# A GNN layer with a mixture feed-forward: all exponents in one batch, and a new order of the work around tiles 7 to 10

## The chip, the core and the metric

The kernel runs on one core of a Trainium2 chip. It has five engines with a queue each: TensorE (PE, matmuls), VectorE (DVE), ScalarE (ACT), GpSimd (POOL) and SyncE (SP, which issues most DMAs). An engine takes its instructions in order, and engines wait for each other on semaphores. The metric is the device time of one execution in microseconds, as a median over runs.

## What is computed

```python
def gnn(x, adj, ...):                       # on layernorm(x); 1354 tokens of 256
    mask = (adj > 0); deg = mask.sum(1)
    agg = mask @ x / max(deg, 1)
    combined = concat([x @ W_self + b_self, agg @ W_nb + b_nb])
    return relu(combined @ W_comb + b_comb)

def ffn(x, ...):                            # on layernorm(x); 128 experts
    distances = norm(x[:, None] - positions[None])
    interactions = scales / (distances + 0.1)
    attn = softmax(interactions)            # over the experts
    out = einsum('tn,td,nde->te', attn, x, value_weight)
    return out @ out_W.T + out_b

x = x + gnn(layernorm(x), ...)
x = x + ffn(layernorm(x), ...)
```

Nearly all the arithmetic is the einsum: each token times each of 128 matrices of 256 by 256, weighted by the softmax.

## The kernel before

The 1354 tokens lie in 11 tiles of 128 (tile 10 has 74). The program is written out by hand, engine by engine, with explicit semaphores; no scheduler reorders it. The order in the text is the order in each queue.

**The first stage** (some 80 us) makes the graph layer. Its last loop, `for s in range(TILES)`, runs on all engines, one tile a pass: PE aggregates tile s (`agg`); DVE adds it and takes its moments; ACT takes the square root (`deviation`), DVE inverts it (`rstd`, `shift`, semaphore `scale2`), and ACT writes the normalised tile (`norm`). PE transposes that (`turn_tile`), ACT copies the transpose twice (`turned_tokens`, lines 659 and 661; semaphore `xT2_hi`), and PE multiplies it with the positions (`cross_products`, lines 1169 to 1179). ACT turns the products into distances (`distances`: relu on line 672, square root on 675, and for tiles 9 and 10 an addition on 679). DVE makes the interactions and each token's peak (`interactions`, lines 979 to 981).

**The softmax** ends with ACT: it negates the peaks (`negate`, line 687), takes the exponents with their sums (`exponent`, 697), DVE inverts the sums (`invert_total`, 973), and ACT scales (`weights`, 703, semaphore `attn_made`). ACT takes square roots and exponents from different function tables; the instruction that changes the table is ACT_TABLE_LOAD in the trace. Before, the exponents stand in three places: tiles 0 to 4 at the pass s = 9, tiles 5 to 8 after the distances of tile 10, and tiles 9 and 10 later. There are three loads in this stretch: to the exponents at s = 9, back to the square root for tile 10, and to the exponents again.

**The second stage** is the einsum, in 64 chunks of 2 experts. Tiles 0 to 2 are "plain" (`plain_products`, 6 matmuls of 512 columns, lines 1194 to 1196, into PSUM bank 7). Tiles 3 to 10 form four pairs, "sets" q = 0 to 3 (`set_products`, 7 blocks of 3 matmuls of 256 columns, lines 1213 to 1215), in a scheme with 7 products for 8. ACT scales the plain results by the weights (`scale_plain`, line 710; the first time `first_plain`), and DVE adds a set's results with their weights in four instructions (`add_set`, lines 952 and 953). A set's PSUM columns are shared with the set two before it. So PE waits for DVE twice in each set: before the first block until the set before last is added (`set_added`), and before the last block, j = 6, until three of the four instructions on the last set are done (`set_rear`).

The chunks 0 and 1 are the **ramp**, eight sets written out (`RAMP`, `ramp_set`), numbered here from 0: set 0 is computed inside the pass s = 9 (`first_set`), set 1 around the cross products of tiles 9 and 10, and sets 2 to 7 after them with the plain products between. Ramp set n of DVE waits for `set_done` (PE) and for the weights of both tiles of its pair, counted in the order `WEIGHED = (3, 4, 5, 6, 0, 7, 8, 1, 9, 10, 2)`. Set 2 is the first that needs the second chunk's matrices, split in a high and a low part: ACT makes the high ones (`high_raw(1)`, line 579, `high_mix(1)`, line 583), POOL the low ones (`low_raw`, `low_mix`, line 413; semaphore `v_made`). After the ramp a loop runs over the other chunks.

Of the kernel before, what the change touches and what calls it, by code (L numbers as in the profile page):

```python
# [63 lines left out]
def gnn_ffn(nc, x, adj, W_self, b_self, W_nb, b_nb, W_comb, b_comb,  # L64
# [22 lines left out]
    with ctx:  # L87
# [483 lines left out]
        def _(act):  # L571
# [112 lines left out]
            def negate(a, b):  # L684
                r = rows(b - 1)
                act.wait_ge(inter, b)
                nc.scalar.activation(neg_max[0:r, a:b], peak[0:r, a:b], ACT.Copy, scale=-1.0).then_inc(negated, 1)
                act.wait_ge(negated, (5, 9, 10, 11).index(b) + 1)

            def exponents(a, b):  # L690
                negate(a, b)
                for t in range(a, b):
                    exponent(t)
# [6 lines left out]
            def weights(t):  # L700
                r = rows(t)
                act.wait_ge(total_inv, t + 1)
                nc.scalar.activation(attn[0:r, t], attn[0:r, t], ACT.Copy, scale=total[0:r, t:t + 1])\
                  .then_inc(attn_made, 1)
# [14 lines left out]
            for s in range(TILES):  # L719
# [26 lines left out]
                elif s == 9:  # L746
# [3 lines left out]
                    negate(0, 5)  # L750
                    exponent(0)
                    norm()
                    for t in range(1, 5):
                        exponent(t)
                else:
                    deviation()
                    distances(8)
                    turned_tokens(9)
                    norm()

            for t in (3, 4):
                weights(t)
            distances(9)
            turned_tokens(LAST)
            act.wait_ge(v_in[1], 16)
            act.wait_ge(agg, TILES)
            high_raw(1)
            distances(10)
            act.wait_ge(v_mixed, 2)
            high_mix(1)  # L770
            exponents(5, 9)
            for t in (5, 6, 0):
                weights(t)
            first_plain(0)
            for t in (7, 8, 1):
                weights(t)
            high_mixed_tokens(SETS - 2)
            exponents(9, 10)
            exponents(10, 11)
# [80 lines left out]
        def _(dve):  # L860
# [109 lines left out]
            def invert_total(t):  # L970
                r = rows(t)
                dve.wait_ge(exped, t + 1)
# [13 lines left out]
            for s in range(TILES):  # L986
# [17 lines left out]
                if s >= 8:  # L1004
                    interactions(s - 3)
                if s == LAST:
                    for t in range(5):
                        invert_total(t)
# [4 lines left out]
                if 3 <= s < 8:  # L1013
# [13 lines left out]
            for n in range(2, 8):  # L1027
# [50 lines left out]
        def _(pe):  # L1078
# [300 lines left out]
```

## Time and profile before

| | |
|---|---|
| median of 3 runs | 1020.0 us (1019.64 to 1022.17) |
| the profiled execution | 1021.55 us, of which the span of the core is 1019.8 us |
| PE busy | 1003.8 us, 98% of the span |
| DVE busy | 908.0 us, 89% |
| ACT busy | 357.1 us, 35% |
| POOL busy | 771.3 us, 76% |
| mean granted clock of PE | 0.995 of full speed |

The span is the time in which the profile sees instructions; what is left of the execution lies around it. Busy shares are averages over the whole span, and most of that is the loop. The change touches some 30 us between the two stages, so only the rows of that stretch say what it is worth. "Granted clock" is the share of TensorE's full speed that the chip gave it.

### The profile page before, as it was taken

What the parts mean: (1) busy time and instruction counts of PE and PEld (TensorE: products, weight loads), DVE (VectorE), ACT (ScalarE), POOL (GpSimd) and SP (SyncE); (2) the same over time, 40 slices, a digit from 0 to 9 for tenths busy, and PEclk for the clock granted to TensorE, in tenths of its full rate; (3) what the DMA queues carried; (4) which work ended last, traced back from release to release, by engine and by line L of the source; (5) the groups of instructions that cost most, each with busy time, mean ns of one, the idle gap of its engine ahead of it and who ended that gap; (6) DMA issues with size and microseconds to landing.
All of it is one profiled execution on the core that took longest, in us unless ns stands there. A gap on an engine that the chain in (4) does not pass through costs nothing.

```text
span 1019.8 us, 20546 instructions
## 1 busy us (share of the span) xinstructions
PE 1003.8 (98%) x7200; PEld 939.1 (92%) x7200; DVE 908.0 (89%) x1271; ACT 357.1 (35%) x755; POOL 771.3 (76%) x674
## 2 busy tenths in 40 slices
PE   9997999999999999999999999999999999999997
PEld 7896899999999999999999999999999999999996
DVE  5888899999999999999999999999999999999996
ACT  3667433332333323333223333233332333323322
POOL 3446797777877778777788777887778877778764
PEclk9998999999999999999999999999999999999999
DMA  7410110111111111101111011110111111111001
GB/s 248 164 65 1 27 57 23 39 41 41 41 26 36 41 41 41 38 23 41 41 41 41 21 41 41 41 41 22 40 41 41 41 23 38 41 41 41 21 1 56
DMA packets 23573, 45.66 MB, mean 45 GB/s; under 512 B 1830, under 2 KB 5306, under 8 KB 23556
## 3 DMA queue, kind: packets, MB, share of 16 engines
q1 hardware_dynamic: 22980, 44.39, 14.1%
q10 hardware_dynamic: 576, 1.05, 0.4%
q8 instruction: 10, 0.16, 0.1%
q14 instruction: 7, 0.06, 0.0%
HBM read 44.05 MB, written 1.39 MB: 45 GB/s over the span
## 4 chain that ended last, share of the span: by engine, by line
PE 93%; DVE 4%; ACT 1%; DMA 0%; issue 0%; ACTq 0%; DVEq 0%
PE ps L1213 21%; PE ps L1215 20%; PE ps L1214 20%; PE ps L1195 9%; PE ps L1194 9%; PE ps L1196 9%; PE ps L1345 1%; DVE attn L980 1%; DVE normed L953 1%; PE ps L1154 1%; PE ps L1156 1%; DVE mask L924 1%; PE ps L1155 1%; DMA early<-in_L_gnn_W_nb_dram 0%; PE ps L1102 0%
## 5 line engine op out<-in xcount | busy, mean ns | idle before, releaser
L953 DVE SCALAR_TENSOR_TENSOR skip<-ps,attn_cur,skip 128x640 f32<-128x640 f32 x496 | 404.2, 878 | 37.6 <-PE ps L1215 37.6
L953 DVE SCALAR_TENSOR_TENSOR normed<-ps,attn_cur,normed 128x640 f32<-128x640 f32 x496 | 399.4, 876 | 37.7 <-PE ps L1215 37.7
L710 ACT ACTIVATE adj_sb<-ps,attn_cur 128x256 f32<-128x256 f32 x374 | 157.0, 471 | 599.4 <-PE ps L1196 590.1
L417 POOL TENSOR_TENSOR early<-early,adj_sb 128x512 f32<-128x512 f32 x189 | 232.7, 1232 | 164.2 <-ACT adj_sb L710 164.2
L1213 PE MATMUL ps<-y_hi,t_hi 128*128 128x256 f32 x896 | 252.4, 282 | 1.1 <-DVE skip L953 0.5
L1213 PE MATMUL ps<-v_hi,t_hi 128*128 128x256 f32 x896 | 252.6, 282 | 0.8 <-ACT attn L672 0.5
L1215 PE MATMUL ps<-y_hi,t_lo 128*128 128x256 f32 x896 | 251.9, 281 | 0.0
L1214 PE MATMUL ps<-v_lo,t_hi 128*128 128x256 f32 x896 | 251.6, 281 | 0.0
L1215 PE MATMUL ps<-v_hi,t_lo 128*128 128x256 f32 x896 | 251.4, 281 | 0.0
L1214 PE MATMUL ps<-y_lo,t_hi 128*128 128x256 f32 x896 | 251.2, 280 | 0.0
L1213 PEld LDWEIGHTS ps<-v_hi,t_hi 128*128 128x128 f32 x896 | 169.0, 189 | 7.4 <-ACT attn L672 0.9
L1213 PEld LDWEIGHTS ps<-y_hi,t_hi 128*128 128x128 f32 x896 | 168.4, 188 | 7.8 <-POOL y_lo L413 0.8
L1214 PEld LDWEIGHTS ps<-v_lo,t_hi 128*128 128x128 f32 x896 | 169.0, 189 | 5.5
L1214 PEld LDWEIGHTS ps<-y_lo,t_hi 128*128 128x128 f32 x896 | 168.7, 188 | 5.4
L1215 PEld LDWEIGHTS ps<-y_hi,t_lo 128*128 128x128 f32 x896 | 169.4, 189 | 0.0
L1215 PEld LDWEIGHTS ps<-v_hi,t_lo 128*128 128x128 f32 x896 | 169.2, 189 | 0.0
L405 POOL TENSOR_TENSOR y_lo<-v_raw,y_hi 128x1024 fp32r<-128x1024 f32 (+1 forms) x33 | 78.3, 2375 | 2.9 <-ACT y_hi L579 2.9
L413 POOL TENSOR_TENSOR v_lo<-v_mix,v_hi 128x1024 fp32r<-128x1024 f32 x32 | 77.2, 2411 | 3.3 <-ACT v_hi L583 3.3
L405 POOL TENSOR_TENSOR v_lo<-v_raw,v_hi 128x1024 fp32r<-128x1024 f32 x32 | 77.4, 2420 | 1.4 <-ACT v_hi L579 1.4
L413 POOL TENSOR_TENSOR y_lo<-v_mix,y_hi 128x1024 fp32r<-128x1024 f32 (+1 forms) x33 | 78.4, 2376 | 0.0
L1195 PE MATMUL ps<-v_lo,t_hi 128*128 128x512 f32 x192 | 76.5, 399 | 0.0
L1194 PE MATMUL ps<-v_hi,t_hi 128*128 128x512 f32 x192 | 76.2, 397 | 0.0
(160 smaller groups left out, 1373.8 us busy)
## 6 DMA issues: line engine op xcount, KB each, us to landing
v_raw<-_L_ffn_value_weight_dram SPq DMA_DIRECT2D x64, 512.0 KB, 3.6
adj_sb<-in_adj_dram SPq DMA_DIRECT2D x10, 677.0 KB, 5.5
x_sb<-in_x_dram SPq DMA_DIRECT2D x2, 512.0 KB, 6.4
out_dram<-b_rep SPq DMA_DIRECT2D x6, 128.0 KB, 1.7
early<-in_L_gnn_W_comb_dram ACTq DMA_DIRECT2D x2, 256.0 KB, 6.6
adj_sb<-in_adj_dram SPq DMA_DIRECT2D x1, 391.4 KB
early<-in_L_gnn_W_self_dram ACTq DMA_DIRECT2D x1, 256.0 KB, 3.4
early<-in_L_gnn_W_nb_dram ACTq DMA_DIRECT2D x1, 256.0 KB, 5.0
```

The lines of the kernel that those rows point to most:

```text
L405: nc.gpsimd.tensor_tensor(v_lo[b][:, 0:4, e].rearrange("p j n c -> p n j c"), v_raw[:, b, e].rearrange("p n (j c) -> p n j c", j=4), v_hi[ ...
L413: last = nc.gpsimd.tensor_tensor(v_lo[b][:, hi], v_mix[:, at], v_hi[b][:, hi].bitcast(F32), ALU.subtract)
L417: return nc.gpsimd.tensor_tensor(plain_acc[:, t], plain_acc[:, t], scaled[t], ALU.add)
L710: last = nc.scalar.activation(to[:, e].rearrange("p (j c) -> p j c", j=2), src[:, e], ACT.Copy, scale=cols(e))
L924: nc.vector.tensor_scalar(mask[0:r, i % 2, 0:T], adj_sb[0:r, i % ADJ_RING, :], 0.0, None, ALU.is_gt)\
L953: return nc.vector.scalar_tensor_tensor(a, five_at(q, h, e, r), scalar(r, t, e), a, ALU.mult, ALU.add)
L1194: nc.tensor.matmul(dst, hi, vh, start=(k == 0), stop=False)
L1195: nc.tensor.matmul(dst, hi, vl, start=False, stop=False)
L1196: last = nc.tensor.matmul(dst, lo, vh, start=False, stop=(k == K - 1))
L1213: nc.tensor.matmul(dst, hi, vh, start=True, stop=False)
L1214: nc.tensor.matmul(dst, hi, vl, start=False, stop=False)
L1215: last = nc.tensor.matmul(dst, lo, vh, start=False, stop=True)
```

## The change

On ACT the exponents of tiles 0 to 4 leave the pass s = 9, and no exponent is taken before the distances of tile 10 are done. Behind them one `negate` takes the peaks of tiles 0 to 8, and the exponents follow in the order of `WEIGHED`: those of tiles 3 to 6 with their weights, then 0, 7, 8, 1, then 9, 10, 2. The weights of tiles 3 and 4, which stood ahead of the distances of tile 9, now stand behind four exponents. `high_raw(1)` moves ahead of the distances of tile 8, `high_mix(1)` ahead of the distances of tile 10, and `deviation` of tile 10 behind the distances of tile 8 and the copies of tile 9.

On DVE the scaling of tile 10 (`rstd`, `shift`) goes ahead of tile 7's interactions; ramp set 0 goes from behind tile 8's interactions to behind all interactions and the first four inverted sums. On PE the plain products of tile 0 go ahead of the last three blocks of ramp set 1; for that they wait for ten distances (`dist2`), since bank 7 held the transposes of odd tiles.

```diff
-                act.wait_ge(negated, (5, 9, 10, 11).index(b) + 1)
+                act.wait_ge(negated, (9, 10, 11).index(b) + 1)
...
             def weights(t):
                 r = rows(t)
-                act.wait_ge(total_inv, t + 1)
+                act.wait_ge(total_inv, WEIGHED.index(t) + 1)
...
                     deviation()
                     turned_tokens(8)
                     distances(7)
-                    negate(0, 5)
-                    exponent(0)
                     norm()
-                    for t in range(1, 5):
-                        exponent(t)
                 else:
-                    deviation()
+                    act.wait_ge(v_in[1], 16)
+                    act.wait_ge(agg, TILES)
+                    high_raw(1)
                     distances(8)
                     turned_tokens(9)
+                    deviation()
                     norm()
 
-            for t in (3, 4):
-                weights(t)
             distances(9)
             turned_tokens(LAST)
-            act.wait_ge(v_in[1], 16)
-            act.wait_ge(agg, TILES)
-            high_raw(1)
-            distances(10)
             act.wait_ge(v_mixed, 2)
             high_mix(1)
-            exponents(5, 9)
-            for t in (5, 6, 0):
+            distances(10)
+            negate(0, 9)
+            for t in (3, 4, 5, 6):
+                exponent(t)
+            for t in (3, 4, 5, 6):
                 weights(t)
+            for t in (0, 7, 8, 1):
+                exponent(t)
+            high_mixed_tokens(SETS - 2)
+            negate(9, 10)
+            exponent(9)
+            negate(10, 11)
+            exponent(10)
+            exponent(2)
+            weights(0)
             first_plain(0)
             for t in (7, 8, 1):
                 weights(t)
-            high_mixed_tokens(SETS - 2)
-            exponents(9, 10)
-            exponents(10, 11)
             first_plain(1)
...
-                if s >= 8:
+                if s in (8, 9):
                     interactions(s - 3)
-                if s == LAST:
-                    for t in range(5):
-                        invert_total(t)
...
-                if 3 <= s < 8:
+                if 3 <= s < 8 or s == LAST:
                     interactions(s - 3)
...
-            interactions(8)
+            for t in (8, 9, 10):
+                interactions(t)
+            for t in (3, 4, 5, 6):
+                invert_total(t)
             ramp_set(0)
-            interactions(9)
-            interactions(10)
-            for t in range(5, 9):
+            for t in (0, 7, 8, 1):
                 invert_total(t)
             ramp_set(1)
-            for t in range(9, TILES):
+            for t in (9, 10, 2):
                 invert_total(t)
...
+            pe.wait_ge(dist2, LAST)
+            plain_products(0, 0)
             pe.wait_ge(dist2, TILES)
             set_products(1, 0, 1, range(4, 7))
 
-            plain_products(0, 0)
             ramp_set(2, 1, 0)
```

ACT, the passes s = 9 and s = 10, before. Lines 672 and 675 are the distances of tile 7 and then of tile 8, 697 the exponents, 728 the normalised tiles 9 and 10, 659 and 661 the copies of tile 9's transpose.

```order
L672 ACTIVATE attn<-ps,z_norm 128x128
L675 ACTIVATE attn<-attn 128x128
L687 ACTIVATE neg_max<-peak 128x5
L697 ACT_TABLE_LOAD
L697 ACTIVATE attn,total<-attn,neg_max 128x128
L728 ACTIVATE normed<-x_sb,shift,rstd 128x256
L697 ACTIVATE attn,total<-attn,neg_max 128x128 x4
L724 ACT_TABLE_LOAD
L724 ACTIVATE std<-mv,eps 74x1
L672 ACTIVATE attn<-ps,z_norm 128x128
L675 ACTIVATE attn<-attn 128x128
L659 ACTIVATE early<-ps 128x256
```

The same place now, where line 723 is `norm`, 719 `deviation` and 579 `high_raw(1)`.

```order
L675 ACTIVATE attn<-attn 128x128
L723 ACTIVATE normed<-x_sb,shift,rstd 128x256
L579 ACTIVATE y_hi<-v_raw 128x2x4x128
L672 ACTIVATE attn<-ps,z_norm 128x128
L675 ACTIVATE attn<-attn 128x128
L659 ACTIVATE early<-ps 128x256
L661 ACTIVATE t_hi<-ps 128x256
L719 ACTIVATE std<-mv,eps 74x1
L723 ACTIVATE normed<-x_sb,shift,rstd 74x256
```

Between the distances of tiles 7 and 8 two table loads and five exponents are gone, and one copy of 1024 columns has come in.

DVE, behind the last pass, before. Lines 979 to 981 are interactions (of tile 8, then 9), 952 and 953 the four instructions of ramp set 0.

```order
L979 TENSOR_SCALAR attn<-attn 128x128 [waits dist]
L980 RECIPROCAL attn<-attn 128x128 [waits dve_step]
L981 ISA attn,peak<-attn,scales_bc 128x128 [waits dve_step]
L981 ISA peak 128x1
L952 TENSOR_SCALAR skip<-ps,attn 128x640 [waits set_done,attn_made]
L952 TENSOR_SCALAR skip<-ps,attn 128x640
L953 SCALAR_TENSOR_TENSOR skip<-ps,attn,skip 128x640 [waits set_half] x2
L980 RECIPROCAL attn<-attn 128x128 [waits dist]
```

And now, from the interactions of tile 10 (74 rows) on; 970 inverts the sums.

```order
L977 RECIPROCAL attn<-attn 74x128 [waits dist]
L978 ISA attn,peak<-attn,scales_bc 74x128 [waits dve_step]
L978 ISA peak 74x1
L970 RECIPROCAL total<-total 128x1 [waits exped] x4
L949 TENSOR_SCALAR skip<-ps,attn 128x640 [waits set_done,attn_made]
L949 TENSOR_SCALAR skip<-ps,attn 128x640
L950 SCALAR_TENSOR_TENSOR skip<-ps,attn,skip 128x640 [waits set_half] x2
L970 RECIPROCAL total<-total 128x1 [waits exped] x4
```

Ramp set 0 stands behind tile 10's interactions and behind four sums that wait for exponents.

PE now, from the cross products of tile 10 to the start of ramp set 2 (every third row of a block is like the first; 1191 to 1193 are the plain products, 1210 to 1212 the sets).

```order
L1176 MATMUL ps<-posT,early 74x128 x2
L1191 MATMUL ps<-v_hi,t_hi 128x512 [waits dist2]
...
L1210 MATMUL ps<-v_hi,t_hi 128x256 [waits dist2]
...
L1210 MATMUL ps<-v_hi,t_hi 128x256 [waits set_rear]
L1211 MATMUL ps<-v_lo,t_hi 128x256
L1212 MATMUL ps<-v_hi,t_lo 128x256
L1210 MATMUL ps<-y_hi,t_hi 128x256 [waits xT2_lo,set_added,pair_made,v_made]
```

Before, the six plain products stood between the block that waits for `set_rear` and the first block of ramp set 2; the two waits now stand one block apart.

## Rows read from the trace of the kernel before

**Rows 1.** The page's chain of work that ended last, shares by engine.

```profile
PE 93%; DVE 4%; ACT 1%; DMA 0%; issue 0%; ACTq 0%; DVEq 0%
```

**Rows 2.** Windows: stretch, length, busy (instructions) per engine, granted clock, DMA share, GB/s.

```profile
89.70:92.00 2.30, 0.05 (x1) 0.00 (x0) 0.76 (x5) 2.26 (x7) 0.00 (x0) 1.00 0.00 0
92.50:102.50 10.00, 8.13 (x28) 6.12 (x29) 7.45 (x18) 8.74 (x26) 6.60 (x7) 0.50 0.00 1
102.50:103.00 0.50, 0.50 (x5) 0.50 (x5) 0.50 (x1) 0.41 (x2) 0.00 (x0) 0.76 0.00 0
130.00:144.00 14.00, 14.00 (x103) 13.19 (x102) 12.73 (x17) 5.47 (x10) 13.68 (x12) 1.00 0.15 37
```

**Rows 3.** Timeline of PE: start, duration, instruction, idle time before it and its releaser.

```profile
38.50 0.66 PE L1258 MATMUL ps<-posT_sq,ones 128*128 128x128 f32 x4
...
92.09 0.32 PE L1169 MATMUL ps<-pos_norm,shares 64*128 64x128 f32 x1 [2.34 <-ACT t_hi L661]
...
95.20 0.38 PE L1169 MATMUL ps<-pos_norm,shares 64*74 64x128 f32 x1 [1.32 <-ACT t_hi L661]
...
97.16 0.58 PE L1213 MATMUL ps<-v_hi,t_hi 128*128 128x256 f32 x1 [0.51 <-ACT attn L672]
...
98.18 0.41 PE L1214 MATMUL ps<-v_lo,t_hi 128*128 128x256 f32 x1
98.39 0.41 PE L1215 MATMUL ps<-v_hi,t_lo 128*128 128x256 f32 x1
...
102.05 0.58 PE L1213 MATMUL ps<-y_hi,t_hi 128*128 128x256 f32 x1
...
106.33 0.28 PE L1213 MATMUL ps<-y_hi,t_hi 128*128 128x256 f32 x1
...
110.99 0.28 PE L1213 MATMUL ps<-v_hi,t_hi 128*128 128x256 f32 x1
...
114.89 0.28 PE L1213 MATMUL ps<-v_hi,t_hi 128*128 128x256 f32 x1
```

**Rows 4.** Timeline of ACT around the exponents.

```profile
87.16 0.59 ACT L728 ACTIVATE normed<-x_sb,shift,rstd 128x256 f32<-128x256 f32 x1
...
89.31 1.28 ACT L724 ACT_TABLE_LOAD   x1
...
90.80 0.35 ACT L672 ACTIVATE attn<-ps,z_norm 128x128 f32<-128x128 f32 x1
...
93.55 0.37 ACT L672 ACTIVATE attn<-ps,z_norm 128x128 f32<-128x128 f32 x1 [0.45 <-PE ps L1179]
...
96.74 0.36 ACT L672 ACTIVATE attn<-ps,z_norm 74x128 f32<-74x128 f32 x1 [0.65 <-PE ps L1179]
...
97.70 1.04 ACT L583 ACTIVATE y_hi<-v_mix 128x1024 fp32r<-128x1024 f32 x1
98.64 0.19 ACT L687 ACTIVATE neg_max<-peak 128x4 f32<-128x4 f32 x1
...
100.15 0.40 ACT L697 ACTIVATE attn<-attn,neg_max 128x128 f32<-128x128 f32 x1
...
101.70 0.97 ACT L703 ACTIVATE attn<-attn,total 128x128 f32<-128x128 f32 x3
```

**Rows 5.** Timeline of DVE: tile 9's shift, tile 8's interactions, ramp sets 0 and 1.

```profile
85.84 0.21 DVE L1011 SCALAR_TENSOR_TENSOR shift<-mv,rstd 128x1 f32<-128x1 f32 x1
...
91.52 0.23 DVE L979 TENSOR_SCALAR attn<-attn 128x128 f32<-128x128 f32 x1 [0.24 <-ACT attn L675]
...
93.14 1.68 DVE L952 TENSOR_SCALAR skip<-ps,attn 128x640 f32<-128x640 f32 x2
...
102.42 1.68 DVE L952 TENSOR_SCALAR skip<-ps,attn 128x640 f32<-128x640 f32 x2 [0.42 <-ACT attn L703]
...
105.66 0.17 DVE L973 RECIPROCAL total<-total 128x1 f32<-128x1 f32 x1
```

**Rows 6.** Timeline of POOL: the low parts of the second chunk's mixed matrices.

```profile
99.40 2.60 POOL L413 TENSOR_TENSOR y_lo<-v_mix,y_hi 128x512 fp32r<-128x512 f32 x2
```

More of the change, by code:

```diff
@@ L687, in negate @@
                 nc.scalar.activation(neg_max[0:r, a:b], peak[0:r, a:b], ACT.Copy, scale=-1.0).then_inc(negated, 1)
-                act.wait_ge(negated, (5, 9, 10, 11).index(b) + 1)
-            def exponents(a, b):
-                negate(a, b)
-                for t in range(a, b):
-                    exponent(t)
+                act.wait_ge(negated, (9, 10, 11).index(b) + 1)
             def exponent(t):
@@ L749, in _ @@
                     distances(7)
-                    negate(0, 5)
-                    exponent(0)
                     norm()
-                    for t in range(1, 5):
-                        exponent(t)
-                else:
-                    deviation()
+                else:
+                    act.wait_ge(v_in[1], 16)
+                    act.wait_ge(agg, TILES)
+                    high_raw(1)
                     distances(8)
                     turned_tokens(9)
+                    deviation()
                     norm()
-            for t in (3, 4):
-                weights(t)
             distances(9)
             turned_tokens(LAST)
-            act.wait_ge(v_in[1], 16)
-            act.wait_ge(agg, TILES)
-            high_raw(1)
-            distances(10)
             act.wait_ge(v_mixed, 2)
             high_mix(1)
-            exponents(5, 9)
-            for t in (5, 6, 0):
-                weights(t)
+            distances(10)
[3 more added lines that the diff above has]
+            for t in (3, 4, 5, 6):
+                weights(t)
+            for t in (0, 7, 8, 1):
[7 more added lines that the diff above has]
+            weights(0)
             first_plain(0)
@@ L971, in invert_total @@
                 r = rows(t)
-                dve.wait_ge(exped, t + 1)
+                dve.wait_ge(exped, WEIGHED.index(t) + 1)
                 nc.vector.reciprocal(total[0:r, t:t + 1], total[0:r, t:t + 1]).then_inc(total_inv, 1)
@@ L1016, in _ @@
                     make_mask(s + 4)
-            interactions(8)
+            for t in (8, 9, 10):
+                interactions(t)
+            for t in (3, 4, 5, 6):
+                invert_total(t)
             ramp_set(0)
-            interactions(9)
-            interactions(10)
-            for t in range(5, 9):
+            for t in (0, 7, 8, 1):
                 invert_total(t)
             ramp_set(1)
-            for t in range(9, TILES):
+            for t in (9, 10, 2):
                 invert_total(t)
-            for n in range(2, 8):
+            ramp_set(2)
+            ramp_set(3)
+            for n in range(4, 8):
                 ramp_set(n)
```

## The prediction

> **What bounds the kernel now.** Three views, in this order. First the chain of work that ended last: it is TensorE for 93% of the span [rows 1], and in a stretch of the loop PE is busy all of the 14 us [rows 2]. So nothing is won by making another engine faster there, and nothing makes up for lost time either: whatever moment PE enters the loop at, the end moves with it. The change lies ahead of the loop, so the second view is PE's timeline between the two stages [rows 3]. PE waits 2.34 us for the copy of tile 9's transpose (until 92.09), 1.32 us for that of tile 10 (until 95.20) and 0.51 us for tile 10's distances (until 97.16). It then runs without a hole worth naming to 106.33. Third, ACT's timeline shows why tile 9's copy is late: a table load for the exponents (one of three here, the row shows the second), five exponents and a load back stand ahead of it [rows 4]. The windows add the clock: PE does next to nothing from 89.7 to 92.0, the granted clock is half from 92.5 to 102.5, and it comes back within the next half microsecond [rows 2].
>
> The mark by which I measure is the start of ramp set 3, at 106.33 [rows 3]: from there PE has the same work in the same order in both kernels. In the kernel before, ramp set 2 begins at 102.05, just behind POOL's low parts, which end at 99.40 + 2.60 = 102.00 [rows 3, 6]. DVE's adds of set 0 were long done: they begin at 93.14 [rows 5].
>
> **The change part by part.**
>
> *Tile 9's normalisation.* DVE has its shift at 85.84 + 0.21 = 86.05 [rows 5], but ACT writes the tile at 87.16 [rows 4], behind a load and an exponent. Now it follows DVE directly, at about 86.08: 1.1 us earlier.
>
> *Tile 9's cross products.* Behind the normalised tile (0.59) comes `high_raw(1)`, new here. Its like, `high_mix(1)` with the same 1024 columns, keeps ACT 0.94 us (97.70 to 98.64) [rows 4]. So the distances of tile 8 start at 86.08 + 0.59 + 0.94 = 87.61, before at 90.80. From there to tile 9's cross products it was 92.09 - 90.80 = 1.29 [rows 3, 4]; they start at 88.90, 3.2 us earlier. PE's hole of 2.34 us is all but gone: its four blocks of set 1 end about 1.1 us earlier as well.
>
> *Tile 10's cross products and distances.* From cross products to distances it took 1.54 at half clock (95.20 to 96.74). At full clock, four such passes take 0.66 with the clock at 1.00 [rows 3], and I estimate 1.05 for the whole. From tile 9's distances to tile 10's cross products it was 95.20 - 93.55 = 1.65. Tile 9 then has its distances at 88.90 + 1.05 to 1.46 (what it was, partly at half clock), say 90.15; tile 10 its cross products at 91.80 and its distances at 92.85 to 93.35, say 93.1 (before 96.74). The scaling of tile 10, now ahead of tile 7's interactions, fits in between: before, from ACT's deviation (89.31 + 1.28 = 90.59) to DVE's next piece (91.52) it was 0.93 [rows 4, 5].
>
> *The batch.* From tile 10's distances to ACT's next instruction 0.96 (96.74 to 97.70). From `negate` to the first exponent, load included, 1.51 (98.64 to 100.15). Four exponents, 1.55 (to 101.70) [rows 4]. From the first weight to DVE's start with two of them 0.72 (101.70 to 102.42) [rows 5]. The sum is 93.1 + 0.96 + 1.51 + 1.55 + 0.72 = 97.84 for ramp set 0 on DVE, which began at 93.14: it is the one thing that gets later, by 4.7 us. The `negate` at 94.06 needs the interactions of tiles 7 and 8: they start at about 88.7 + 0.93 = 89.6 and take 1.62 each (91.52 to 93.14), so they are done by 92.9. DVE does not hold it up.
>
> *The new wait.* PE's last block of set 1 waits for three of DVE's four adds, ramp set 2 for all four. Four take 3.24 (102.42 to 105.66) [rows 5]. So the last block starts at 97.84 + 2.43 and a little, 100.35, and ramp set 2 at about 101.15 instead of 102.05: 0.9 us earlier. The halves of the two cross-product ranges give 100.7 to 101.6. Behind the waiting block on PE's queue stands everything else; the wait is not covered, since PE has only tile 0's plain products and two blocks left: 18 passes of 256 columns' worth, under 4 us at half clock (0.21 each, 98.18 to 98.39 [rows 3]), from about 93.1. So PE idles from 97 at the latest to 100.35, over 3 us, more than the 2.34 us after which the clock fell in this trace.
>
> *POOL.* `high_raw(1)` and `high_mix(1)` come earlier by 4 us and more, so POOL's low parts, which set the 102.05, are due near 96 and no longer last. What was won here is what the new wait takes.
>
> *The clock.* A ramp set with its plain products takes 114.89 - 110.99 = 3.90 us at full clock [rows 3], and at half 0.213 x (21 + 2 x 6) = 7.0. In the kernel before, PE resumed at 97.16 and the clock was back at about 102.7 (0.76 on average from 102.5 to 103.0 [rows 2]), 5.6 us later. Most of that slow stretch lay on work that ended before POOL was ready; ramp set 2 paid only 4.28 instead of 3.90 for it. Now PE resumes at 100.35, and the slow stretch lies on ramp set 2. With the same 5.6 us it lasts to 105.95: 4.8 of the 7.0 us, 69% of the set, are done by then, the rest takes 0.31 x 3.90 = 1.2, and ramp set 3 starts at 107.2 instead of 106.33, **0.85 us later**. The bounds are a set at full clock, 101.15 + 3.90 = 105.05 (1.3 earlier), and at half clock to its end, 108.15 (1.8 later). I take the one case that the trace shows, since the idle time before it is of the same kind and longer.
>
> On the clock, the Trainium skill ("TensorE: Matmul & The Clock Gate", "HAM oscillation — how this bites in real kernels") speaks against such a change: where each block of matmuls is followed by a long enough wait, each next block starts at half clock. By that the saved wait at 92 is worth less than it looks, since the wait at 97 to 100 brings the slow clock back; this trace agrees for the one long hole that it has.
>
> *What costs nothing.* The tails of the softmax (tiles 0, 7, 8, 1, 9, 10, 2) stay ahead of who needs them: DVE's set 1 needs tiles 5 and 6 alone, done with the first batch. The plain products of tile 1 wait for ACT's `first_plain(0)`, now behind five more exponents and a copy; that is due about when PE would be ready at full clock, and before it at half.
>
> **The sum.** Against the profiled execution's span of 1019.8: -0.9 for the start of ramp set 2, +1.75 for its length (101.15 to 107.2, 6.05 us, against 4.28), together +0.85, so 1020.65. That execution took 1021.55, 1.55 more than the median of the runs; I add the difference to the median: 1020.0 + 0.8 = **1020.8 us**.
>
> **The rivals.**
>
> *The clock comes back early, or stays* (0.17). For it: the holes at 92 and 95 shrink, and the slow stretch need not last 5.6 us. Against it: over 3 us of idle time just before. Ramp set 2 then ends up to 1.3 us earlier than before: 1018.7.
>
> *The table loads come off the end* (0.08). Two of three loads of 1.28 [rows 4] are gone; if ACT's chain alone set the start of ramp set 2, that would be 2.6 us: 1017.4. Against it: the start was POOL's, and DVE's set 0 moves the other way. The Trainium skill has this as a rule: "ScalarE: Activation LUTs", "Table sets: the hidden batching unit", says to do all of one function set before switching, and "What ACT_TABLE_LOAD costs" gives about 2.66 us for a switch, a drain included. By that figure it would be 5.3 us and 1014.7; the trace, with 1.51 from `negate` to the first exponent, shows no such drain. I give 0.02 of the 0.08 to a gain of that size.
>
> *The slow clock lasts through ramp set 3* (0.07). This is the other side. If the waits of PE for DVE in sets 2 and 3 keep the clock at half, set 3 with its plain products takes 7.0 instead of 4.66 (106.33 to 110.99 [rows 3]), 2.3 on top of 1.8: 1024.2. It passes the bound of 3.06 us (0.3%, about what a measurement of this kernel can tell from no change) once the clock stays at half to about 112, twice as long after the resumption as before. Against it: at half clock PE is slower than DVE, so those waits vanish.
>
> *The batch starts late* (0.08). POOL's low parts move beside the interactions on DVE; if they slow each other, `negate` waits for tile 8. It has 1.2 us to spare; beyond that each microsecond goes to the end, together some 1.8 to 2.6: 1021.8 to 1022.6.
>
> **How the numbers follow.** The forecast has 0.60, with a range of its own from 1019.7 to 1021.8 (the clock one to two microseconds earlier, or not before set 2 ends). The early clock adds 1018.7 below and the late batch 1022.5 above; that leaves out the two outer rivals, 0.15, and a little of the late batch. So 1018.7 to 1022.5. Faster by over 0.3% (under 1016.9): 0.03, the larger gain of the loads and a little more. Slower by over 0.3% (above 1023.1): 0.08, the lasting slow clock and the tail of the late batch. Within: 0.89.
>
> **What would show it.** In the trace after: one table load between the distances of tile 10 and the first exponent, none before it; cross products of tiles 9 and 10 near 88.9 and 91.8; ramp set 0 on DVE near 97.8; a hole of PE of 3 us or more before the last block of set 1, ended by DVE; ramp set 2 from about 101.15, at half clock for most of its length; ramp set 3 near 107.2. The prediction is wrong if DVE's set 0 starts before 96.5 or after 99, if PE has no such hole, or if the clock is at full through ramp set 2.

## The result: slower by 4.2 us, and the profile after

| | before | after |
|---|---|---|
| median | 1021.37 us (6 runs, 1019.64 to 1022.36) | 1025.62 us (6 runs, 1024.54 to 1026.63) |
| ratio | | 1.0041, 95% interval 1.0030 to 1.0052 |
| span of the profiled execution | 1019.8 us | 1022.8 us |

The forecast was 0.8 us slower; it is 4.2 us slower, above the range. Two lines of the page after, the busy times with their shares of the span and the chain that ended last (as [rows 1]):

```profile
PE 1002.4 (98%) x7200; PEld 938.5 (92%) x7200; DVE 911.7 (89%) x1271; ACT 354.5 (35%) x752; POOL 771.1 (75%) x674
...
PE 91%; DVE 6%; ACT 1%; DMA 1%; issue 1%; SPq 0%; DVEq 0%; ACTq 0%
```

DVE has gained two points in the chain and 3.7 us of busy time (908.0 before), though it has the same work to do. One instruction accounts for it: it takes 4.8 us more than its equals. The timeline of DVE after, from tile 9's shift on (start, duration, instruction, idle time before it and its releaser):

```profile
84.67 0.21 DVE L1005 SCALAR_TENSOR_TENSOR shift<-mv,rstd 128x1 f32<-128x1 f32 x1
...
88.35 0.21 DVE L976 TENSOR_SCALAR attn<-attn 128x128 f32<-128x128 f32 x1
88.60 0.95 DVE L977 RECIPROCAL attn<-attn 128x128 f32<-128x128 f32 x1
89.58 5.11 DVE L978 CUSTOM_DVE_ANT_0 attn<-attn,scales_bc 128x128 f32<-128x128 f32 x1
...
95.86 0.29 DVE L978 CUSTOM_DVE_ANT_0 attn<-attn,scales_bc 128x128 f32<-128x128 f32 x1
...
99.99 0.88 DVE L949 TENSOR_SCALAR skip<-ps,attn 128x640 f32<-128x640 f32 x1 [0.42 <-ACT attn L698]
```

Line 978 multiplies a tile's inverted distances with the scales and takes the largest. It takes 0.29 us for tile 8 (95.86) and 5.11 us for tile 7 (89.58). What POOL did meanwhile, in its timeline:

```profile
88.53 0.34 POOL L469 TENSOR_SCALAR z_norm<-mv,rstd 74x1 f32<-74x1 f32 x1
88.83 2.52 POOL L405 TENSOR_TENSOR y_lo<-v_raw,y_hi 128x512 fp32r<-128x512 f32 x2
91.30 0.73 POOL L439 TENSOR_TENSOR t_lo<-early,t_hi 128x256 fp32r<-128x256 f32 x1
91.99 2.56 POOL L413 TENSOR_TENSOR y_lo<-v_mix,y_hi 128x512 fp32r<-128x512 f32 x2
```

These are the low parts of the second chunk, which the change's earlier copies let start at 88.83 instead of 96.17. There is no gap between them, and the run ends at 94.55; DVE's instruction ends at 94.69, 0.14 us later. ACT and PE show what waits behind it. ACT:

```profile
84.92 0.60 ACT L723 ACTIVATE normed<-x_sb,shift,rstd 128x256 f32<-128x256 f32 x1 [0.72 <-DVE shift L1005]
...
86.37 0.34 ACT L672 ACTIVATE attn<-ps,z_norm 128x128 f32<-128x128 f32 x1
...
91.99 0.36 ACT L672 ACTIVATE attn<-ps,z_norm 74x128 f32<-74x128 f32 x1 [0.50 <-PE ps L1176]
...
96.20 0.21 ACT L687 ACTIVATE neg_max<-peak 128x9 f32<-128x9 f32 x1 [3.17 <-DVE peak L978]
96.43 1.28 ACT L692 ACT_TABLE_LOAD   x1
97.72 0.40 ACT L692 ACTIVATE attn<-attn,neg_max 128x128 f32<-128x128 f32 x1
```

PE, with the cross products of tiles 9 and 10, the last block of set 1, the beginnings of ramp sets 2 and 3, and a later wait for DVE's adds (128.47) that recurs at the same point of PE's order in the other traces:

```profile
87.66 0.32 PE L1166 MATMUL ps<-pos_norm,shares 64*128 64x128 f32 x1
...
90.59 0.28 PE L1166 MATMUL ps<-pos_norm,shares 64*74 64x128 f32 x1 [0.98 <-ACT t_hi L661]
...
102.51 0.58 PE L1210 MATMUL ps<-v_hi,t_hi 128*128 128x256 f32 x1 [7.36 <-DVE skip L950]
...
103.39 0.55 PE L1210 MATMUL ps<-y_hi,t_hi 128*128 128x256 f32 x1
...
109.40 0.28 PE L1210 MATMUL ps<-y_hi,t_hi 128*128 128x256 f32 x1
...
128.47 0.39 PE L1210 MATMUL ps<-y_hi,t_hi 128*128 128x256 f32 x1 [0.51 <-DVE normed L950]
```

`negate` waits 3.17 us for the peaks of tile 8, and PE 7.36 us for set 0's adds. All this stands 1.17 us earlier than the kernel before on the clock of the trace, since the first stage, in which nothing was changed, ended earlier in this execution: tile 9's shift ends at 84.88, before at 86.05 [rows 5]. (It lies between 84.9 and 86.05 in the traces that follow, too, except in a_split, which lengthens the first stage.) So the shift's end is the zero from which I compare. The start of ramp set 3 lies 20.28 us behind it before [rows 3], and 24.52 after: **4.24 us later**. The medians differ by as much; the spans of these two executions differ by 3.0, which is the 4.24 less the 1.17 from the first stage.

### The profile page after: what moved, and what is told of

It reads as the page before. It is cut to its first block, busy times and chain, and to the rows that moved or that the text cites. A ratio compares the mean times of both kernels' runs of the same rounds, so it can differ in the third digit from the quotient of the medians.

```text
span 1022.8 us, 20543 instructions
## 1 busy us (share of the span) xinstructions
PE 1002.4 (98%) x7200; PEld 938.5 (92%) x7200; DVE 911.7 (89%) x1271; ACT 354.5 (35%) x752; POOL 771.1 (75%) x674
## 4 chain that ended last, share of the span: by engine, by line
PE 91%; DVE 6%; ACT 1%; DMA 1%; issue 1%; SPq 0%; DVEq 0%; ACTq 0%
PE ps L1210 21%; PE ps L1212 20%; PE ps L1211 20%; PE ps L1192 9%; PE ps L1191 9%; PE ps L1193 9%; DVE attn L977 1%; DMA b_cols<-in_L_gnn_b_nb_dram 1%; DVE attn L978 1%; PE ps L1343 1%; PE ps L1151 1%; DVE normed L950 1%; PE ps L1153 1%; PE ps L1152 0%; DVE mask L921 0%
```

## The experiments

Two theories. **A**: POOL's run of low parts, now beside the interactions on DVE, holds up a DVE instruction that reads two tensors from SBUF. **B**: the loss lies in the changed order itself, tile 10's scaling ahead of tile 7's interactions, or the batch behind tile 10's distances.

### a_wait: POOL starts its run only when all interactions are done

```diff
+            pool.wait_ge(inter, TILES)
             pool.wait_ge(v_hi_raw, 2)
             low_raw(1, 2)
```

> The changed kernel, with POOL's low parts of the second chunk (low_raw(1) and what follows) held back until all eleven interactions are made; nothing else differs. Theory A (the two-input instruction of tile 7's interactions cannot get at its data while POOL runs without a gap; that is the 5.11 us): the instruction takes about 0.3 us, the negation of the nine peaks starts about 8.0 us after tile 9's shift instead of 11.3, ramp set 3 about 21 us after it instead of 24.5, and the time is 3 us and more below the changed kernel, within 0.2% of the kernel before. Theory B (the late batch comes from the order on VectorE, tile 10's scaling ahead of tile 7's interactions, or from the batch itself): the instruction may be short, but the time stays within 1 us of the changed kernel, since POOL's low parts now end later.

1022.39 us, ratio 1.0011 (1.0002 to 1.0020). DVE's timeline, the shift and the scaling of tiles 7 and 8:

```profile
85.23 0.21 DVE L1006 SCALAR_TENSOR_TENSOR shift<-mv,rstd 128x1 f32<-128x1 f32 x1
...
90.15 0.29 DVE L979 CUSTOM_DVE_ANT_0 attn<-attn,scales_bc 128x128 f32<-128x128 f32 x1
...
91.61 0.29 DVE L979 CUSTOM_DVE_ANT_0 attn<-attn,scales_bc 128x128 f32<-128x128 f32 x1
```

And PE's, the same places as above:

```profile
99.38 0.58 PE L1211 MATMUL ps<-v_hi,t_hi 128*128 128x256 f32 x1 [5.24 <-DVE skip L951]
...
100.31 0.58 PE L1211 MATMUL ps<-y_hi,t_hi 128*128 128x256 f32 x1
...
106.00 0.28 PE L1211 MATMUL ps<-y_hi,t_hi 128*128 128x256 f32 x1
...
125.07 0.38 PE L1211 MATMUL ps<-y_hi,t_hi 128*128 128x256 f32 x1 [0.51 <-DVE normed L951]
```

Both take 0.29. Ramp set 2 begins 14.87 us behind the shift; the forecast had 15.10 (101.15 less 86.05), the kernel before has 16.00. With everything else of the change in place, 3.2 us of the loss are gone, and what is left, 0.8 us in the medians (the interval: 0.2 to 2.0), is what the prediction said of the whole change. In this one trace less is left: ramp set 3 starts 20.56 us behind the shift (106.00 less 85.44), 0.28 later than before. The granted clock is 0.50 for only 4.7 us here after PE resumes (99.38 to about 104.1), against 5.6 before, so the match with the forecast's 0.8 is in part luck (more on this below).

### a_dve: tile 7's interactions ahead of tile 10's scaling again

```diff
-                if s in (8, 9):
+                if s >= 8:
                     interactions(s - 3)
...
-                if 3 <= s < 8 or s == LAST:
+                if 3 <= s < 8:
                     interactions(s - 3)
```

> The changed kernel with tile 7's interactions ahead of tile 10's scaling again, as before; nothing else differs. Theory A: tile 7's instruction now runs before POOL begins its low parts and takes 0.3 us, but tile 8's meets them and is held until they end, so the negation still starts about 11 us after tile 9's shift and the time is within 1 us of the changed kernel. Theory B: the negation starts about 8 us after the shift, and the time falls by 3 us.

1024.62 us, ratio 1.0034 (1.0022 to 1.0046): the loss stays. Tile 7 now gets through in 0.65, and tile 8 is caught in its place:

```profile
88.03 0.65 DVE L978 CUSTOM_DVE_ANT_0 attn<-attn,scales_bc 128x128 f32<-128x128 f32 x1
...
90.10 5.12 DVE L978 CUSTOM_DVE_ANT_0 attn<-attn,scales_bc 128x128 f32<-128x128 f32 x1
```

It ends at 95.22, 0.15 behind POOL's run (92.50 + 2.57 = 95.07 there). Theory B is out as far as the order on DVE goes, and a_wait takes the batch out as the main cause: with it in place, at most 2.0 us are left.

### a_split: the reduction taken out of the instruction

```diff
-                nc.vector.tensor_tensor_reduce(out=attn[0:r, t], in0=attn[0:r, t], in1=scales_bc[0:r, :], scale=1.0,
-                                               scalar=LOWEST, op0=ALU.mult, op1=ALU.max,
-                                               accum_out=peak[0:r, t:t + 1]).then_inc(inter, 1)
+                then(nc.vector.tensor_tensor(attn[0:r, t], attn[0:r, t], scales_bc[0:r, :], ALU.mult))
+                nc.vector.tensor_reduce(peak[0:r, t:t + 1], attn[0:r, t], op=ALU.max, axis=mybir.AxisListType.X).then_inc(inter, 1)
```

> The changed kernel, with the reduction instruction of the interactions (product and maximum in one) split into a product of two tensors and a maximum of one. Theory A, for any VectorE instruction with two SBUF tensors: the product of tile 7 takes the 4 to 5 us now, and the maximum 0.2. If instead only the reduction instruction is held, the product takes 0.2 to 0.7, and the negation starts about 8.5 us after tile 9's shift.

DVE has tile 6's product and reduction first and tile 7's behind them; the POOL line is one that ran beside tile 6's reduction.

```profile
87.94 0.28 DVE L979 TENSOR_REDUCE peak<-attn 128x1 f32<-128x128 f32 x1
...
93.36 5.12 DVE L978 TENSOR_TENSOR attn<-attn,scales_bc 128x128 f32<-128x128 f32 x1
98.52 0.29 DVE L979 TENSOR_REDUCE peak<-attn 128x1 f32<-128x128 f32 x1
```

```profile
87.71 0.51 POOL L426 TENSOR_TENSOR early<-early 128x128 f32<-128x128 f32 x1
```

Tile 7's product with its two inputs takes 5.12 us, to 98.48, 0.15 behind the end of POOL's run (98.33). Its reduction comes when that run is over, so it says nothing; but tile 6's reduction, with one input, stood beside POOL's L426 (87.71 to 88.22) and took 0.28. (1029.29 us in a single run; the split lengthens every tile's interactions, so that time is not compared.)

### a_gap, a_gap2, a_gap0: where POOL's run has a gap

In a_gap POOL waits for its own result behind each of the first two low parts, in a_gap2 behind the second alone, and in a_gap0 before the first alone:

```diff
+            pool.wait_ge(z_norm_made, TILES)
             pool.wait_ge(v_hi_raw, 2)
-            low_raw(1, 2)
+            then(low_raw(1, 2))
```

The first line is a_gap0's, the last one a_gap2's (`then` waits for the instruction that it is given).

> The changed kernel, with POOL waiting for each of the two instructions of low_raw(1) to end before it issues the next, as it does in mix_experts; nothing else differs. Theory A with a passage at any gap of POOL: tile 7's instruction ends behind the first of them, after 0.5 to 0.7 us instead of 5.1, and the time is 3 us below the changed kernel. If it still takes over 4 us, a short gap is not enough, and what lets it through is an idle POOL.

> The changed kernel with one gap in POOL's run: behind the second of the two first low parts POOL waits for its own result before tile 10's low part. Theory A (DVE gets in at the first gap of POOL's run, and not before): tile 7's scaling, which comes about 0.7 us into the first low part, is let in when the second ends, so it takes 1.8 to 2.2 us instead of 5.11; negate about 0.3 us late, 1023 us (1022 to 1024). Rival (the hold goes to the end of the whole run or is set by its length): 4.5 to 5.2 us and 1025 us or more.

> The changed kernel with a gap ahead of POOL's run alone (POOL waits for its own norm of tile 10 before the first low part), none inside it. It asks why, in the kernel before and with the copies late, where POOL's run began after an idle stretch, an instruction of DVE got in at an end of a POOL instruction without a gap. Theory A1 (what counts is the run from the first low part on): tile 7's scaling is held about 5 us as in the changed kernel, 1025.5 us. A2 (what counts is whether the first low part follows another POOL instruction without a gap): it is let in at the first end, 0.5 to 0.8 us, and 1022 to 1023 us.

| | scaling of tile 7 | time | ratio |
|---|---|---|---|
| after | 5.11 us | 1025.62 us | 1.0041 (1.0030 to 1.0052) |
| a_gap | 0.68 us | 1022.63 us | 1.0011 (1.0002 to 1.0020) |
| a_gap2 | 1.92 us | 1022.61 us | 1.0014 (1.0005 to 1.0024) |
| a_gap0 | 0.78 us | 1021.89 us, a single run | |
| a_gap0_timed (the same) | 0.81 us | 1023.07 us | 1.0019 (1.0009 to 1.0028) |

In a_gap2 DVE gets in at the first gap and not before: POOL's second low part ends at 89.28 + 2.52 = 91.80, DVE's instruction at 91.95. The surprise is a_gap0, so it was run a second time, timed:

> The same kernel as a_gap0 (one wait of POOL ahead of its run), timed in rounds beside the kernel before, since a_gap0 was one look. If the wait ahead of the run is what lets DVE in: tile 7's scaling under 1 us again and 1022.5 us (1022 to 1023.2), as with a gap inside the run. If that look was chance: about 5 us for that instruction and 1025.5 us.

DVE and POOL in the second of the two runs:

```profile
89.89 0.81 DVE L979 CUSTOM_DVE_ANT_0 attn<-attn,scales_bc 128x128 f32<-128x128 f32 x1
...
90.63 1.31 DVE L977 TENSOR_SCALAR attn<-attn 128x128 f32<-128x128 f32 x1
```

```profile
88.84 0.34 POOL L469 TENSOR_SCALAR z_norm<-mv,rstd 74x1 f32<-74x1 f32 x1
89.26 2.60 POOL L405 TENSOR_TENSOR y_lo<-v_raw,y_hi 128x512 fp32r<-128x512 f32 x2
```

Between POOL's norm of tile 10 (to 89.18) and the first low part there are now 0.08 us; in the kernel after, the one starts before the other's record ends (88.83 against 88.87). The run itself has no gap in it, and still DVE gets in at the ends of POOL's instructions: 90.70 lies 0.14 behind the end of the first of the two low parts (half of their 2.60), 91.94 lies 0.08 behind the second's (91.86). So theory A as I first held it, that DVE gets in at gaps of the run alone, is too simple: A2, written down as the other way, came true twice.

### a_parts: the same run in shorter instructions

Each of the second chunk's low parts in four instructions instead of two:

```diff
-            low_raw(1, 2)
+            for e in (slice(0, 1), slice(1, 2)):
+                for j in (0, 2):
+                    nc.gpsimd.tensor_tensor(v_lo[1][:, j:j + 2, e].rearrange("p j n c -> p n j c"),
+                                            v_raw[:, 1, e, j * P:(j + 2) * P].rearrange("p n (j c) -> p n j c", j=2),
+                                            v_hi[1][:, j:j + 2, e].bitcast(F32).rearrange("p j n c -> p n j c"),
+                                            ALU.subtract)
...
-            low_mix(1, 2)
+            low_mix(1, 4)
```

> The changed kernel with POOL's low parts of the second chunk cut in four instructions each instead of two, half as long, still back to back. Theory A (DVE gets in only where POOL's run has a gap): tile 7's scaling is held to the end of the run, about 5 us, negate about 3.3 us late as in the changed kernel, 1025.5 us (1024.5 to 1027). Rival (DVE gets in at an end of a POOL instruction, and the long ones were only few): it is let in within 1.5 us, negate at most 1.2 us late, 1022 to 1023.5 us.

1025.46 us (a single run), and the instruction of DVE and POOL's run:

```profile
90.40 5.68 DVE L983 CUSTOM_DVE_ANT_0 attn<-attn,scales_bc 128x128 f32<-128x128 f32 x1
```

```profile
89.65 2.80 POOL L476 TENSOR_TENSOR y_lo<-v_raw,y_hi 128x256 fp32r<-128x256 f32 x4
92.39 0.75 POOL L439 TENSOR_TENSOR t_lo<-early,t_hi 128x256 fp32r<-128x256 f32 x1
93.08 2.85 POOL L413 TENSOR_TENSOR y_lo<-v_mix,y_hi 128x256 fp32r<-128x256 f32 x4
```

Held past the ends of seven instructions, to 96.08, 0.15 behind the run's end at 95.93. Shorter instructions don't help.

### a_late and b_copies: the copies' place

a_late is the changed kernel with `high_raw(1)` and `high_mix(1)` back at their old places; b_copies is the kernel before with them at the new ones. In both, the `deviation` of tile 10 moves with them. What moves in both (a_late in this direction, b_copies in the other):

```diff
                 else:
-                    act.wait_ge(v_in[1], 16)
-                    act.wait_ge(agg, TILES)
-                    high_raw(1)
+                    deviation()
                     distances(8)
                     turned_tokens(9)
-                    deviation()
                     norm()
...
             turned_tokens(LAST)
-            act.wait_ge(v_mixed, 2)
-            high_mix(1)
+            act.wait_ge(v_in[1], 16)
+            act.wait_ge(agg, TILES)
+            high_raw(1)
             distances(10)
+            act.wait_ge(v_mixed, 2)
+            high_mix(1)
```

> The changed kernel with that one part undone: the two copies of the second chunk's high parts behind tile 10's turned tokens, as in the kernel before, and everything else as changed. POOL's run then starts about 3 us later and meets not tile 7's but tile 9's interactions, which in the changed order stand ahead of the first inverses. Theory A: tile 7's and 8's scaling 0.3 to 1.2 us each, tile 9's held about 5 us, first weights and ramp set 0 on DVE about 3.5 to 4 us later than in a_wait (11.4 us behind tile 9's shift there), 1025.5 us (1024 to 1027.5). Rival (only tile 7's interactions could be held, since negate waits for them): all interactions under 1.3 us, 1022 to 1023.5 us.

1022.82 us, ratio 1.0015 (1.0005 to 1.0024). I had expected tile 9's scaling to be caught; it came at 91.68, 0.41 us before POOL's run began (92.09), and only tile 10's met it, in the third of the five instructions. It was let in at that one's end, after 0.76 us:

```profile
91.68 0.29 DVE L978 CUSTOM_DVE_ANT_0 attn<-attn,scales_bc 128x128 f32<-128x128 f32 x1
...
94.72 0.76 DVE L978 CUSTOM_DVE_ANT_0 attn<-attn,scales_bc 74x128 f32<-74x128 f32 x1
```

The time still says what was asked: undoing this part takes the loss from 4.2 us to 1.5 by the ratios, so within the changed order the copies' place is what costs most of it.

> The kernel before, with one part of the change alone: ACT's two copies of the second chunk's high parts where the change puts them, so that POOL's low parts start early, against tile 8's interactions. Theory A: tile 8's scaling of the interactions is held 4.5 to 5.2 us on DVE until POOL's gapless run has ended, ramp set 0 on DVE starts 4 us later than in the kernel before (91.5 us there); but the low parts are ready 4 us or more earlier, and they ended the wait ahead of ramp set 2 there, so the time moves little: 1020.5 us (1019 to 1023). Rival (the hold comes only with the new order of exponents): no interaction over 1.2 us, 1018 to 1020 us.

1022.27 us, ratio 1.0003 (0.9994 to 1.0012). In the kernel before, the early copies cost nothing that can be measured, but not for the reason that I gave: tile 8's scaling took 1.91 us (94.50 to 96.41, 0.15 behind the end of POOL's second low part), not 4.5 to 5.2. (Ramp set 0 began on DVE at 96.34, and in the kernel before at 93.14 [rows 5], not at 91.5 as I wrote.) POOL's next piece waits for ACT's copy of tile 10's transpose, which ended at 96.05, only 0.2 us ahead of that low part's end; in the kernel after it was 0.8 us ahead (90.54 and 91.35).

### v_fast, v_fast2: what the batch costs without the hold

If PE's 5.24 us in a_wait are the wait for tile 10's distances and the batch, then exponents of tiles 3 and 4 that don't wait for tile 10's square root give them back. v_fast does that (with POOL waiting for tile 8's interactions):

```diff
             turned_tokens(LAST)
+            negate(0, 7)
+            for t in (3, 4):
+                exponent(t)
+            relu(LAST)
+            for t in (3, 4):
+                weights(t)
             act.wait_ge(v_mixed, 2)
             high_mix(1)
-            distances(10)
-            negate(0, 9)
...
+            roots(LAST)
+            negate(7, 9)
```

> The changed kernel with POOL's first low part waiting for tile 8's interactions, and with the exponents of tiles 3 and 4 (then 5, 6 and 0) ahead of the square root of tile 10: its Relu alone stays early, its root comes behind the first plain scaling, with one table load more each way (1.28 us each). DVE does ramp sets 0 and 1 ahead of the interactions of tiles 9 and 10. Theory A (the loss was a hold on DVE by POOL's gapless run; what is left is the wait of TensorE for the first ramp set): no interaction over 1.2 us, first exponent about 7.2 us behind tile 9's shift (9.1 in a_wait), ramp set 2 about 12.6 behind it (14.9 in a_wait, 16.0 in the kernel before), TensorE's wait ahead of the last block of set 1 about 3 us instead of 5.24, and 1019.5 us (1018.3 to 1021). Rival (the batch behind tile 10 is not what set the pace, the low parts or the added table loads are): ramp set 2 no earlier than in a_wait, 1022 to 1024 us.

1022.38 us, ratio 1.0010 (1.0001 to 1.0019): the early gain came (ramp set 2 at 97.45, 12.4 us behind the shift) and was lost again before the last block of ramp set 3:

```profile
106.95 0.39 PE L1226 MATMUL ps<-y_hi,t_hi 128*128 128x256 f32 x1 [3.22 <-DVE skip L963]
```

On DVE the interactions of tiles 9 and 10 stood ahead of ramp set 2's adds. v_fast2 puts them behind, and takes the exponents of tiles 1 and 2 with the early ones (`WEIGHED` is changed to match). The part on DVE:

```diff
             ramp_set(1)
-            interactions(9)
-            interactions(10)
-            for t in (7, 8, 1):
+            ramp_set(2)
+            for t in (7, 8):
                 invert_total(t)
-            ramp_set(2)
+            interactions(9)
+            interactions(10)
+            ramp_set(3)
```

> v_fast, in which TensorE gained 2.5 us up to ramp set 2 (97.45) and lost 3.22 again ahead of the last block of ramp set 3 (106.95), where it waited for ramp set 2's adds on DVE, queued there behind the interactions of tiles 9 and 10 and the inverses of 7, 8 and 1 (101.14 to 104.43). Here the exponents of tiles 1 and 2 come with the early ones, ramp set 2's adds stand right behind ramp set 1's, and the interactions of tiles 9 and 10 behind them. Theory A (the stage is set by when DVE's ramp sets can start, and the rest of the early gain comes through once nothing on DVE stands ahead of ramp set 2): the wait ahead of ramp set 3's last block falls from 3.22 to about 0.8 us, the slow clock behind it (0.79 us for the first plain matmul at 107.80) is gone, and 1019 us (1018 to 1020.8). Rival (the gain is given back again further on, at ramp sets 4 and 5 or in the loop): a wait of 2 us or more behind 104 us, and 1021 to 1022.5 us.

1020.78 us, ratio 0.9993 (0.9984 to 1.0002): about 1 us less than before, which the interval doesn't tell from no change. PE:

```profile
97.31 0.39 PE L1227 MATMUL ps<-y_hi,t_hi 128*128 128x256 f32 x1 [0.44 <-POOL y_lo L413]
105.61 0.39 PE L1227 MATMUL ps<-y_hi,t_hi 128*128 128x256 f32 x1 [0.51 <-DVE skip L964]
...
123.30 0.39 PE L1227 MATMUL ps<-y_hi,t_hi 128*128 128x256 f32 x1 [0.51 <-DVE normed L964]
```

The wait of 3.22 has shrunk to 0.51. Ramp set 2 begins 12.4 us behind the shift (84.69 + 0.21), 3.6 us earlier than in the kernel before; the later wait for DVE's adds comes 38.40 us behind it, before 39.40 (125.45 in its trace), after 43.59, in a_wait 39.63. So 3.6 us won at ramp set 2 are 1.0 us some 26 us on. A part goes to the clock, which is at 0.63 from 98 to 102 here, behind a wait of PE of 1.10 and one of 0.44:

```profile
98.00:102.00 4.00, 4.00 (x21) 3.82 (x21) 3.07 (x4) 3.85 (x10) 1.68 (x2) 0.63 0.43 133
```

(Columns as in [rows 2].) In v_fast the same stretch was at full clock:

```profile
98.00:104.00 6.00, 5.74 (x43) 5.25 (x41) 5.71 (x12) 5.82 (x14) 3.21 (x5) 1.00 0.25 91
```

Another part lies in two short waits for DVE's adds (0.64 at 111.80 and 0.27 at 112.68) that the kernel before doesn't have.

## Why the prediction was wrong, point by point

The forecast's times, less the 1.17 us by which this execution's first stage was earlier, against what the trace after shows:

| step | forecast | measured |
|---|---|---|
| tile 9 normalised | 84.91 | 84.92 |
| distances of tile 8 | 86.44 | 86.37 |
| cross products of tile 9 | 87.73 | 87.66 |
| cross products of tile 10 | 90.63 | 90.59 |
| distances of tile 10 | 91.93 | 91.99 |
| `negate` | 92.89 | **96.20** |
| from `negate` to the first exponent | 1.51 | 1.52 |
| ramp set 0 on DVE | 96.67 | 99.99 |
| ramp set 2 on PE | 99.98 | 103.39 |
| length of ramp set 2 | 6.05 | 6.01 |
| ramp set 3 on PE | 106.03 | 109.40 |

**The step that failed** is the end of *The batch*: "they start at about 88.7 + 0.93 = 89.6 and take 1.62 each (91.52 to 93.14), so they are done by 92.9. DVE does not hold it up." Tile 7's interactions did start on time, at 88.35 (the forecast's 89.6 less 1.17 is 88.4), but the 1.62 us came from tile 8's in the kernel before, whose scaling (92.77) met only the last 0.08 us of a single tensor-tensor instruction of POOL (92.12 to 92.85). The change had moved POOL's run into this stretch (the prediction's own point *POOL* says so, and counts it as a gain that is no longer last), and I priced the moved run by where it ends, not by what it does to its neighbour. The hold of 4.82 us (5.11 less 0.29) uses up the spare time (the forecast had 1.2, it was 1.5) and makes `negate` 3.31 us late; every later step is late by the same 3.3 to 3.4. With the 0.85 that was forecast, that is the 4.2 us.

**The rival "the batch starts late"** had the mechanism: POOL's low parts and DVE's interactions slow each other, `negate` waits for tile 8. It had 0.08 and a price of 1.8 to 2.6 us. The price was the error, and the chance was low: the trace of the kernel before already had a scaling caught by the same run of POOL, tile 10's, which took 0.78 us and ended 0.15 behind POOL's third instruction (99.44):

```profile
98.81 0.78 DVE L981 CUSTOM_DVE_ANT_0 attn<-attn,scales_bc 74x128 f32<-74x128 f32 x1
```

The price fits where DVE is let in at the next end of a POOL instruction, as there: a_gap0_timed, where it is, is 1.9 us slower than before (0.9 to 2.9, by the ratio). Held to the end of the run, the sum is 4.2.

The Trainium skill has this rule, which the prediction did not use ("SBUF — State Buffer", "Who interferes with whom" and "SBUF: two separate sides"): a DVE instruction with two SBUF inputs contends with a GpSimd instruction that reads SBUF, the one that is first has the shared pair of ports for the whole of its instruction, and the other is blocked, not slowed. The traces agree on what is caught (the product, at 5.12, and not tile 6's reduction, at 0.28). They differ on how long: taken instruction by instruction, that rule would let the hold end with the first low part, near 90.1, after about half a microsecond (an estimate from the Trainium skill's rule and half of the 2.52); it went on through four further instructions of POOL, to 94.69.

**What held.** The table shows it: the gains on ACT and PE came to a tenth of a microsecond, and there is one table load of 1.28. The new wait of PE for DVE is there (7.36, or 5.24 in a_wait without the hold, against "over 3"). The slow clock falls on ramp set 2, as forecast, and gives it 6.01 us; that this is so near the forecast's 6.05 is luck, as the end of this section shows. The granted clock in the windows after (columns as in [rows 2]):

```profile
96.00:98.00 2.00, 0.00 (x0) 0.00 (x0) 1.97 (x6) 1.77 (x3) 0.00 (x0) 0.93 0.63 237
98.00:106.00 8.00, 3.49 (x15) 3.35 (x16) 6.97 (x18) 7.84 (x35) 3.03 (x5) 0.50 0.01 2
106.00:108.00 2.00, 2.00 (x10) 1.90 (x9) 1.08 (x5) 0.31 (x2) 0.04 (x1) 0.51 0.00 0
108.00:110.00 2.00, 2.00 (x14) 1.76 (x14) 0.33 (x1) 0.76 (x3) 0.00 (x0) 1.00 0.00 0
```

It falls during PE's wait and stays at half until about 108.0, 5.5 us after PE resumes at 102.51, against 5.6 in the kernel before. The forecast took the 5.6 us from the one case that it had, and other runs with the same kind of wait differ: 3.4 us in a_gap2 (PE resumed at 100.47) and 6.1 in a_split (106.92). The ends were read from the starts of the matmuls; windows of a_gap2 and then of a_split:

```profile
104.00:106.00 2.00, 2.00 (x14) 1.78 (x13) 1.04 (x5) 0.27 (x1) 0.01 (x1) 1.00 0.00 0
```

```profile
107.00:113.00 6.00, 6.00 (x24) 5.64 (x25) 4.36 (x12) 3.57 (x15) 3.08 (x5) 0.50 0.00 0
```

So the 5.6 us is not a constant of this kernel. At half speed a difference of 2.7 us in it is worth some 1.3 us at ramp set 3, so one trace can be off by as much. In the traces before and after it is nearly the same, so the 4.24 us of their comparison stands.

The rivals *the clock comes back early* and *the table loads come off the end* did not come in the profiled execution; nor did the slow clock reach ramp set 3.

## What to carry to other kernels

When a change moves work of GpSimd, list which DVE instructions with two SBUF inputs it now stands beside, and price such a meeting by GpSimd's whole unbroken run, not by one of its instructions, unless the trace shows the boundary let one in. Where a critical one is caught, move it or make GpSimd wait for it: one wait of GpSimd (0.08 us of gap) took some 2 to 3 us off here. And an instruction whose duration in the new trace is many times that of its equals is the first thing to look for: the page's busy time of DVE (911.7 against 908.0 for equal work) already pointed there.

## What the runs showed of the hardware

- A DVE instruction with two SBUF inputs took 5.11, 5.12, 5.12 and 5.68 us instead of 0.29 (after, a_dve, a_split, a_parts), and each ended 0.14 to 0.15 us behind the last of POOL's tensor-tensor instructions in a row. Instructions beside POOL's that read one SBUF tensor took what they take alone (the reciprocal 0.95, the reduction 0.28), with an exception: the addition to a tile (0.22 elsewhere) took 1.31 us in a_gap0_timed and 1.29 in a_gap0, beside the second low part.
- Whether DVE gets in at an end of a POOL instruction inside a run without gaps differs by how the run began. Behind an idle stretch or a wait (the kernel before, a_late, a_gap0 twice) it got in at the next end; where the run followed POOL's small norm of tile 10 without a gap it was held to the first gap (a_gap, a_gap2) or to the run's end (the four above). In b_copies, of the second kind, it got in at the end of the second instruction, 0.2 us after what POOL's next piece waits for was there. That fits "POOL's next instruction was already in hand", but no run here looks into the queue, so the cause stays open; so does the loss of a_late against a_wait, 0.4 us, which is within the two intervals.
- In v_fast2 waits of PE of 1.10 and 0.44 us stand before a stretch at a granted clock of 0.63; in v_fast, behind waits of 1.20 and 0.43 us at the same two places, it stayed at 1.00 from 98 to 104. What tells the two apart is not shown, and neither is what sets the length of a slow stretch (3.4 to 6.1 us after PE resumed).
